# Adding an expert's down bias on VectorE from a broadcast row instead of by a matmul, with a new order of the early work

**Trace summary.** The page is one execution under the profiler, slowest core; times in us unless marked ns, Lnnn a source line. Parts: engine busy times, 40 slices in busy tenths (PEclk is TensorE's granted clock), DMA queues, the critical chain, the costliest instruction groups (busy, mean ns, idle before and its releaser), DMA issues.

```text
span 178.2 us, 3692 instructions; the slowest of 8 cores (174.3 to 178.2 us)
## 1 busy us (share of the span) xinstructions
PE 164.1 (92%) x1167; PEld 139.6 (78%) x1167; DVE 85.6 (48%) x206; ACT 86.3 (48%) x213; POOL 66.3 (37%) x89
## 2 busy tenths in 40 slices
PE   1594999999999888999999999999999999999992
PEld 1352875766888885487999999999999999999961
DVE  0174387755545548856434254675243432452422
ACT  3036254566542556885542645374355554743310
POOL 1035025588752144670050504533354155234000
PEclk9999799999999999999999999999999999999999
DMA  3999506923617720000186787966776688200001
GB/s 49 264 264 286 170 0 207 408 98 80 279 44 313 248 105 0 6 0 0 30 328 229 234 290 309 295 230 212 325 249 220 258 343 256 97 4 0 0 0 52
DMA packets 4337, 30.22 MB, mean 170 GB/s; under 512 B 496, under 2 KB 1152, under 8 KB 2144
## 3 DMA queue, kind: packets, MB, share of 16 engines
q1 hardware_dynamic: 4032, 29.48, 47.5%
q10 hardware_dynamic: 288, 0.52, 1.1%
HBM read 29.77 MB, written 0.23 MB: 168 GB/s over the span
## 4 chain that ended last, share of the span: by engine, by line
PE 85%; DMA 7%; ACT 2%; DVE 2%; issue 1%; POOL 1%; SPq 0%; DVEq 0%; ACTq 0%; POOLq 0%
PE banks L495 32%; PE banks L312 9%; PE banks L314 7%; PE banks L313 6%; PE banks L478 4%; PE banks L540 4%; DMA x_in<-in_x 4%; PE banks L372 4%; PE banks L450 3%; PE banks L405 3%; DMA ctxT<-in_ctxT 3%; PE banks L418 3%; PE banks L509 3%; PE banks L356 2%; PE banks L429 2%
## 5 line engine op out<-in xcount | busy, mean ns | idle before, releaser
L495 PE MATMUL banks<-slots,weights_raw 128*128 128x128 f32 x512 | 59.8, 275 | 0.3 <-ACT dispatch L648 0.3
L495 PEld LDWEIGHTS banks<-slots,weights_raw 128*128 128x128 f32 x512 | 59.1, 192 | 1.3 <-issue 0.9
L1221 POOL TENSOR_TENSOR down_halves<-weights_raw,down_halves 128x512 fp32r<-128x512 f32 x30 | 37.4, 1270 | 55.3 <-ACT down_halves L648 55.3
L1031 DVE SCALAR_TENSOR_TENSOR hidden<-banks,col_in,gate 128x128 f32<-128x128 f32 x64 | 18.0, 343 | 35.9 <-PE banks L495 35.9
L739 ACT ACTIVATE gate<-banks,col_in 128x128 f32<-128x128 f32 x64 | 18.3, 369 | 13.5 <-PE banks L495 13.3
L648 ACT ACTIVATE hidden_hi<-hidden 128x512 fp32r<-128x512 f32 x15 | 9.5, 631 | 28.4 <-DVE hidden L1031 28.4
L312 PE MATMUL banks<-down_halves,hidden_hi 128*128 128x256 f32 x60 | 18.5, 308 | 0.0
L313 PE MATMUL banks<-down_halves,hidden_hi 128*128 128x256 f32 x60 | 16.9, 282 | 0.0
L314 PE MATMUL banks<-down_halves,hidden_lo 128*128 128x256 f32 x60 | 16.9, 282 | 0.0
L648 ACT ACTIVATE down_halves<-weights_raw 128x1024 fp32r<-128x1024 f32 x15 | 15.7, 1049 | 0.1
L844 DVE TENSOR_TENSOR hidden_lo<-hidden,hidden_hi 128x512 fp32r<-128x512 f32 x15 | 10.3, 690 | 10.6 <-ACT hidden_hi L648 10.6
(11 more groups left out here) (124 smaller groups left out, 240.4 us busy)
## 6 DMA issues: line engine op xcount, KB each, us to landing
weights_raw<-in_experts SPq DMA_DIRECT2D x16, 1536.0 KB, 7.1
se_in<-in_slot_embeds SPq DMA_DIRECT2D x1, 1024.0 KB, 8.4
w_raw<-in_Wk ACTq DMA_DIRECT2D x2, 256.0 KB, 6.0
Wq_s<-in_Wq SPq DMA_DIRECT2D x1, 512.0 KB, 4.5
w_raw<-in_Wv SPq DMA_DIRECT2D x1, 512.0 KB, 5.6
Wo_s<-in_Wo SPq DMA_DIRECT2D x1, 512.0 KB, 7.6
ctxT<-in_ctxT SPq DMA_DIRECT2D x2, 188.0 KB, 5.5
ctxT<-in_ctxT SPq DMA_DIRECT2D x1, 376.0 KB, 5.3
```

The source lines that it names most:

```text
L495: mm = pe.matmul(dst[:, f * R:f * R + R], wraw[:, e % RING, first:first + P], expert_slots(c, e), start=c == 0, stop=c == DC - 1)
L1031: done = dve.scalar_tensor_tensor(out=hid[:, e % 2, f, :], in0=bank(GATE_UP_BANKS[UP])[:, f * R:f * R + R], scalar=bias_of(e, UP, f), in1= ...
L1221: done = pool.tensor_tensor(wd[:, e % DOWN_RING, 1, part], source, raw(wd[:, e % DOWN_RING, 0, part]), ALU.subtract)
```

**Timings so far.**

- median of 3 runs: 179.07 us (178.93 to 181.39)
- the profiled execution: 179.79 us, slowest core's span 178.2 us
- spans of the 8 cores: 174.3 to 178.2 us
- TensorE busy: 164.1 us (92%)
- VectorE, ScalarE, GpSimd busy: 85.6, 86.3, 66.3 us
- chain that ended last: PE 85%, DMA 7%, ACT 2%, DVE 2%

**Task.**

```python
# x (16,112,256), ctx (16,375,256); 8 heads of 64; 16 experts of 64 slots, F = 512
x = x + xattn(layernorm(x), ctx, Wq, Wk, Wv, Wo, bo)

def ffn(x, ...):                       # applied to layernorm(x), added to x
    x = layernorm(x, norm_g, norm_b)
    se = layernorm(slot_embeds, slot_g, slot_b) * scale
    logits = einsum('bnd,esd->bnes', x, se)
    dispatch = softmax(logits, axis=1)
    combine = softmax(logits.reshape(B, N, E * S), axis=-1)
    slots = einsum('bnd,bnes->besd', x, dispatch)
    gate = gelu(einsum('besd,edf->besf', slots, Wg) + bg[None, :, None, :])
    up = einsum('besd,edf->besf', slots, Wu) + bu[None, :, None, :]
    eout = einsum('besf,efo->beso', gate * up, Wd) + bd[None, :, None, :]
    return einsum('bns,bso->bno', combine, eout.reshape(B, E * S, 256))
```

**Modification.** The matmul with the bias, the tiles `pick`, `bd_in`, `bd_hi`, `bd_parts`, and the work on ScalarE and VectorE that made them are gone. With each expert's weights a second transfer brings that expert's bd row, repeated over 128 partitions (128 KB), to a ring of five places. VectorE alone moves both halves of the down product out of PSUM, adding the row; ScalarE's copy is gone. The reload of a ring place waits for VectorE's second output instead of the down product. The order of the early work, the bank table and the division of the moves between ScalarE and VectorE are new; the remainder of the second context's split goes from GpSimd to VectorE.

```diff
-    bd_in, bd_hi = own("bd_in", [3 * E, D]), own("bd_hi", [3 * E, D], F32R)
-    bd_parts, pick = own("bd_parts", [3 * E, D], F32R), own("pick", [3 * E, E], F32R)
+    bd_row = own("bd_row", [P, RING, D])
...
-        sp.dma_start(bd_in[:], bd).then_inc(s_bd_in, 16)
         def load_expert(e):
             sp.dma_start(wraw[:, e % RING, :], experts[e]).then_inc(s_wraw[e % RING], 16)
+            sp.dma_start(bd_row[:, e % RING, :], bd[e:e + 1, :].partition_broadcast(P)).then_inc(s_bd_row[e % RING], 16)
...
         for e in range(RING, E):
-            sp.wait_ge(s_dn_t, e - RING + 1)
+            sp.wait_ge(s_eo[1], e - RING + 1)
             load_expert(e)
...                                                       # in down(e)
-            if e == 0:
-                pe.wait_ge(s_bd, 2)
-                pe.wait_ge(s_pick, 1)
             dst = bank(DOWN_BANKS[e % 2])[:, 0:D]
-            pe.matmul(dst, pick[:, e:e + 1].to_broadcast([3 * E, P]), bd_parts[:], start=True, stop=False)
             if e < E - 1:
                 pe.wait_ge(s_wd_lo, e + 1)
                 pe.wait_ge(s_h_lo, e + 1)
                 product(dst, [
                     (h_hi[:, e % 2, f, :], h_lo[:, e % 2, f, :])
                     + tuple(wd[:, e % DOWN_RING, i, f * D:f * D + D] for i in range(2)) for f in range(FC)],
-                    first=False).then_inc(s_dn_t, 1)
+                    ).then_inc(s_dn_t, 1)
...                                                       # TensorE, ahead of the loop
         first_keys(0, 0)
         first_keys(0, 1)
-        first_keys(0, 2)
         first_keys(1, 0)
         first_keys(1, 1)
+        first_keys(0, 2)
+        first_keys(0, 3)
+        transpose_x()
         first_keys(1, 2)
-        transpose_x()
-        first_keys(0, 3)
         first_keys(1, 3)
+        project_q(0)
         project_k(2)
-        project_q(0)
-        project_v(0, 1)
         scores(0, 0)
         scores(0, 1)
+        project_k(1)
...                                                       # ScalarE
-        def output_first(e):
-            act.wait_ge(s_dn_t, e + 1)
-            need(act, s_cb[0], e // 2 - 1)
-            copy(eo_at(e, 0), bank(DOWN_BANKS[e % 2])[rows_of(0), 0:D]).then_inc(s_eo[0], 1)
...                                                       # VectorE
-        def output_second(e):
+        def outputs(e):
             dve.wait_ge(s_dn_t, e + 1)
-            need(dve, s_cb[1], e // 2 - 1)
-            dve.tensor_copy(eo_at(e, 1), bank(DOWN_BANKS[e % 2])[rows_of(1), 0:D]).then_inc(s_eo[1], 1)
+            dve.wait_ge(s_bd_row[e % RING], 16 * (e // RING + 1))
+            for b in range(B):
+                need(dve, s_cb[b], e // 2 - 1)
+                dve.tensor_tensor(eo_at(e, b), bank(DOWN_BANKS[e % 2])[rows_of(b), 0:D], bd_row[rows_of(b), e % RING, :],
+                                  ALU.add).then_inc(s_eo[b], 1)
...
         statistics_x()
+        context_lo(0)
         weight_lo(WK)
         norm_x()
-        context_lo(0)
-        move_keys(0, 0)
-        move_keys(0, 3)
+        context_lo(1)
+        move_keys(0, 2)
         weight_lo(WV)
...                                                       # GpSimd
         one_over_std_x()
-        context_lo(1)
         scale_gain()
...
-    shared["bd"] = np.concatenate([given["bd"]] * 3)
+    shared["bd"] = given["bd"]
```

More of the change, by code:

```diff
@@ L158, in build @@
     s_x_in, s_se_in, s_rows_in, s_cols_in = sem("x_loaded"), sem("se_loaded"), sem("rows_loaded"), sem("cols_loaded")
-    s_bd_in = sem("bd_loaded")
     s_w_hi, s_w_lo = [sem(f"w{w}_hi") for w in range(2)], [sem(f"w{w}_lo") for w in range(2)]
@@ L173, in build @@
     s_cmax, s_diag, s_lowered, s_cexp = (pair_of_sems(n) for n in ("col_max_s", "diagonal_s", "logits_lowered", "comb_exp"))
-    s_ones, s_bd_hi, s_bd, s_pick = sem("ones_ready"), sem("bd_rounded"), sem("bd_parts_ready"), sem("pick_ready")
+    s_ones = sem("ones_ready")
+    s_bd_row = [sem(f"bd_row{u}_loaded") for u in range(RING)]
     s_part, s_tot_t, s_cinv = sem("comb_parts"), sem("comb_total_t"), sem("comb_inv_s")
@@ L521, in down @@
                 first = 2 * PIECE + f * D
-                mm = pe.matmul(dst, hid[:, e % 2, f, :], wraw[:, e % RING, first:first + D], start=False,
+                mm = pe.matmul(dst, hid[:, e % 2, f, :], wraw[:, e % RING, first:first + D], start=f == 0,
                                stop=f == FC - 1)
@@ L545, in _ @@
         first_keys(0, 1)
-        first_keys(0, 2)
         first_keys(1, 0)
         first_keys(1, 1)
+        first_keys(0, 2)
+        first_keys(0, 3)
+        transpose_x()
         first_keys(1, 2)
-        transpose_x()
-        first_keys(0, 3)
         first_keys(1, 3)
+        project_q(0)
         project_k(2)
-        project_q(0)
-        project_v(0, 1)
         scores(0, 0)
         scores(0, 1)
+        project_k(1)
         project_q(1)
         project_k(0)
-        project_k(1)
         scores(0, 2)
-        project_v(0, 0)
+        project_v(1, 1)
         scores(0, 3)
-        project_v(1, 1)
+        project_v(0, 2)
+        project_v(1, 2)
         scores(1, 0)
+        project_k(3)
+        scores(1, 1)
+        transpose_probs(0, 0)
         transpose_probs(0, 1)
         transpose_probs(0, 2)
[L568 to L573, removed]
+        project_v(0, 1)
         scores(1, 2)
+        scores(1, 3)
+        project_v(1, 0)
         transpose_probs(0, 5)
[L576 to L579, removed]
+        project_v(0, 0)
         transpose_probs(1, 1)
-        attend_values(0, 1)
         transpose_probs(1, 0)
         transpose_probs(1, 2)
-        transpose_embeddings(0)
-        project_v(1, 0)
+        attend_values(0, 0)
+        transpose_probs(0, 3)
+        transpose_probs(0, 4)
+        transpose_embeddings(1)
         project_out(0, 0)
+        attend_values(0, 1)
         transpose_probs(1, 4)
-        transpose_probs(1, 5)
         transpose_probs(1, 3)
         project_out(0, 1)
+        transpose_probs(1, 5)
+        transpose_embeddings(0)
         attend_values(1, 0)
@@ L614, in _ @@
         gather_slots(1, 1)
-        transpose_dispatch(1, 1)
         spread_rowmax(1)
         project_hidden(0, GATE)
+        transpose_dispatch(1, 1)
         project_hidden(0, UP)
@@ L726, in combine_exps @@
             act.activation(lowered, lowered, ACT.Exp).then_inc(s_cexp[b], 1)
[L728 to L731, removed]
         def hidden_gate(e):
@@ L767, in _ @@
         act.dma_start(w_s[WK][:, 1, :], Wk[:, 1, :]).then_inc(s_k_in[1], 16)
+        context_hi(0)
         weight_hi(WK)
-        context_hi(0)
+        move_keys(0, 0)
+        move_keys(0, 1)
         context_hi(1)
-        move_keys(0, 1)
-        move_keys(0, 2)
         move_x()
         weight_hi(WV)
+        move_keys(0, 3)
+        move_queries(0)
         move_keys(1, 2)
-        move_queries(0)
-        round_biases()
         exps(0, 0)
+        move_queries(1)
         exps(0, 1)
+        move_keys(1, 0)
+        move_values(1, 1)
         exps(0, 2)
-        move_values(0, 0)
         exps(0, 3)
-        move_probs(0, 1)
-        move_probs(0, 2)
         move_keys(1, 3)
@@ L787, in _ @@
         exps(1, 1)
-        move_probs(0, 3)
[L789 to L793, removed]
+        move_values(0, 1)
+        exps(1, 2)
+        move_probs(0, 5)
+        exps(1, 3)
+        move_probs(1, 0)
+        move_probs(1, 1)
+        down_hi(0)
+        move_probs(0, 3)
+        move_embeddings(1)
         move_attended(0, 1)
-        move_embeddings(0)
-        move_values(1, 0)
-        down_hi(0)
         move_probs(1, 4)
-        move_attended(1, 0)
+        move_probs(1, 5)
+        move_attended(1, 1)
         move_x2(0)
@@ L807, in _ @@
         dispatch_exps(1, 1)
+        move_rowmax(0)
         move_slots(0, 1)
-        combine_exps(0, 0)
         down_hi(1)
         move_slots(0, 2)
+        combine_exps(0, 0)
+        move_slots(1, 0)
+        combine_exps(0, 1)
+        move_slots(0, 3)
         down_hi(2)
-        move_slots(1, 1)
-        move_dispatch(1, 1)
-        combine_exps(0, 1)
         combine_exps(1, 0)
@@ L821, in _ @@
         hidden_hi(1)
-        output_first(0)
         down_hi(3)
@@ L825, in _ @@
         hidden_hi(2)
-        output_first(1)
         hidden_gate(3)
         hidden_hi(3)
-        output_first(2)
         down_hi(4)
@@ L834, in _ @@
                 hidden_hi(e)
-            output_first(e - 1)
             if e + 1 < E - 1:
                 down_hi(e + 1)
-        output_first(E - 1)
     @block.vector
@@ L998, in move_dispatch @@
             dve.tensor_copy(half_of(disp[:, b, :], half), turn_bank("d", b, half, rows=N)).then_inc(s_dve_moved, 1)
[L1000 to L1006, removed]
         def ones_row():
@@ L1045, in _ @@
         ones_row()
         statistics_x()
+        context_lo(0)
         weight_lo(WK)
         norm_x()
-        context_lo(0)
-        move_keys(0, 0)
-        move_keys(0, 3)
+        context_lo(1)
+        move_keys(0, 2)
```

(69 more changed lines are left out.)

**Estimate beforehand.** TensorE was taken to bound the expert loop. From 179.1 us, 4.2 us went for bias matmuls and 1.3 us for the early order, and 0.2 us came back at the end: 173.8 us, range 171.2 to 176.4.

**Effect.** Faster: a run takes 4.4% less time than it did.

The kernel takes 171.4 us (median of 4 runs, 170.8 to 173.1) against 179.2 us: a ratio of 0.956, 95% interval 0.946 to 0.966. In a second comparison it took 170.2 us against 179.5 us, 0.950 (0.947 to 0.953). Ratios and intervals leave out executions that ran disturbed (the cores of one die at a lower granted clock, or the whole over 1.5% above the fastest), while medians count all, so the two can differ a little. The profiled execution took 170.84 us; its slowest core spans 169.3 us.

A forecast was written before the change was run, and what follows sets the result against it.

The forecast's parts named there:

- TensorE bounds the loop, and VectorE and DMA have room: Expert loop: TensorE busy 24.00 of 24 us; a second VectorE move and 8% more DMA bytes should not reach it.
- A bias matmul is worth 0.12 to 0.31 us, 4.2 us in all: Expert loop: removing 16 bias matmuls saves 1.9 us at 0.12 us each to 5.0 us at 0.31 us; 4.2 us taken.
- The strongest way to no gain: Excess stays with next matmul (1.9 us saved), early order loses 1 us, end 0.4 us: 178.6 us; chance within 2%: 0.21.
- The end costs 0.2 us, at most 0.4 us: Kernel's very end: the two output halves come one after the other instead of together, costing 0.2 us, at most 0.4 us.
- The early order wins 1.3 us net: Early stage: ending TensorE's 2.5 us wait for the second context's remainder wins 2 us, part given back at other waits.
- The sum: Whole kernel: 179.1 - 4.2 + 0.2 - 1.3 = 173.8 us, with chance 0.76 of over 2% faster.

**Why the prediction was right, with the main term half as large as it was.**

The main cause is the cost of the 16 bias matmuls of 48 rows, one per expert in a loop of matmuls of 128 rows. Taking out these 16 matmuls and nothing else brought 179.7 us to 171.3 us, 8.1 us of it by the loop's period (11.89 to 10.88 us for two experts, 0.51 us for each bias matmul); the whole change brought 179.2 us to 171.4 us. What the early order adds to this is small and not settled.

- **TensorE bounds the loop, and VectorE and DMA have room: right.** TensorE was busy 24.00 of 24 us before and after. VectorE's busy time rose from 9 to 12 us to 11 to 15 us, the DMA share to between 0.89 and 0.95, and TensorE waited for neither in the loop of the slowest core. One core of eight had a single wait of 0.9 us for an expert's weights, so the DMA room is nearly used up.
- **A bias matmul is worth 0.12 to 0.31 us, 4.2 us in all: too small, the step that missed.** Measured 0.51 us each, 8.1 us. The prediction read the 0.31 us at the bias matmul, in the chain of work that ended last, as the most that could go, and the 0.32 us at the first product matmul after it as excess that was there anyway. That excess was the second half of the same cost: with the bias matmul gone, this step fell to 0.12 us. Loads of stationary operands, which followed each other by 0.11 us among the product matmuls behind it, were 0.31 us apart into and out of the 48-row matmul. With the operands filled up with zeros to 128 rows the kernel took 173.3 us, and the matmul cost 0.12 us (from the loop's start to the span's end 95.5 us on the slowest core, against 93.5 us without it and 101.7 us with 48 rows; 2.0 / 16 is about 0.12). So the number of rows makes the cost. The Trainium skill, TensorEngine Tiling (Array Packing), section Tiling Modes, says: "Changing tiling mode (not just tile) drains the TensorE". The traces agree in so far as 48 rows between 128 rows cost 0.20 us extra on each side; that 48 rows are such a change of mode is an inference, which no row names.
- **The strongest way to no gain, that the excess over a plain step stays with the next matmul: it didn't come.** The excess left altogether.
- **The end costs 0.2 us, at most 0.4 us: 0.5 us came.** With the bias added by VectorE's two moves one after the other and the old early order kept, the kernel took 9.6 us from the last gate or up product to the end of the span, against 9.1 us with nothing but the bias matmuls taken out. The loop ahead of that took 84.4 us in both, so the moves cost nothing there.
- **The early order wins 1.3 us net: about right in size, not settled.** On one chip the whole change took 170.2 us and the same with the old early order 171.9 us; the ratios differ by 0.7%, 1.2 us, with intervals that overlap a little. TensorE's wait for the remainder of the second context, which the prediction put at 2.5 us, does go, and it had cost more than itself where the granted clock fell behind it. From the end of this wait to the first scores (line 372) the kernel before takes 22.02 - 16.25 = 5.77 us on core 3, where the clock fell, and 18.76 - 14.64 = 4.12 us on core 5, where it didn't. Both had waited 1.81 us. The prediction's sum has no term for these 1.6 us. Other waits took some back, as foreseen: the slowest core after waited 1.5 us for a key product to be moved, and 0.5 us of what the order won ahead of the loop is only a group of transposes that moved into it.
- **The sum.** 173.8 us was forecast with 171.2 to 176.4 us, and 171.4 us came, inside the range by 0.2 us; measured again, the whole change took 170.2 us, which lies below it. That the range held is luck: its width made up for a bias term that was short by 3.9 us. With the measured terms, 8.1 us for the bias matmuls less 0.5 us at the end is 7.6 us, and on the chip of that second measurement the change with the old early order won 7.5 us (179.45 to 171.91 us). On another chip it won 6.5 us (179.7 to 173.2 us); the scatter of the loop's start, 72.7 to 76.5 us over the cores before, is as large as such differences.

Timeline of the kernel before (start, duration, engine, line), core 3 and then core 5, the end of the wait and the first scores:

```profile
16.25 0.41 PE L312 MATMUL banks<-ctxT_hi,w_halves 128*128 128x376 f32 x1 [1.81 <-POOL ctxT_lo L1171]
22.02 1.52 PE L372 MATMUL banks<-kT,qT 64*112 64x376 f32 x8
```
```profile
14.64 0.41 PE L312 MATMUL banks<-ctxT_hi,w_halves 128*128 128x376 f32 x1 [1.81 <-POOL ctxT_lo L1171]
18.76 1.52 PE L372 MATMUL banks<-kT,qT 64*112 64x376 f32 x8
```

Windows of the kernel before on its slowest core, 14 to 22 us, where the clock falls (busy times with counts, and at the end granted clock, DMA share, GB/s):

```profile
14.00:18.00 4.00, 1.53 (x6) 1.24 (x5) 1.80 (x2) 2.61 (x5) 2.27 (x3) 0.87 0.96 296
18.00:22.00 4.00, 4.00 (x16) 3.66 (x16) 1.41 (x4) 1.03 (x2) 0.00 (x0) 0.70 0.59 173
```

the kernel before, core 5, where it didn't fall:

```profile
14.00:18.00 4.00, 3.36 (x18) 3.25 (x19) 1.96 (x4) 1.42 (x3) 0.74 (x3) 1.00 0.96 349
18.00:22.00 4.00, 4.00 (x21) 2.76 (x20) 3.62 (x8) 1.41 (x5) 1.41 (x2) 1.00 0.22 57
```

and the kernel after, core 1 (its slowest core, core 0, has 1.00 in both too):

```profile
14.00:18.00 4.00, 4.00 (x20) 3.19 (x20) 2.06 (x3) 2.58 (x5) 0.52 (x2) 1.00 0.97 310
18.00:22.00 4.00, 4.00 (x24) 3.24 (x21) 3.61 (x8) 1.54 (x5) 0.54 (x1) 1.00 0.42 112
```

**What to carry to other kernels.**

Price a matmul that doesn't fit its neighbours by the starts around it, not by its own row: take the time from the last plain step before it to the first plain step after it, and subtract what those neighbours cost among their like. A matmul of 48 rows in a stream of full ones was dear; other numbers of rows weren't tried. If such a matmul must stay, filling its operands with zero rows to 128 is a change of a few lines and gave here 3.6% of the kernel, against 4.7% for having no such matmul at all. A step of the chain just behind a suspect that is larger than its kin belongs to the suspect until shown otherwise.

**What the runs showed of the hardware.**

- A matmul of 48 rows among matmuls of 128 rows cost 0.51 us, one of 128 rows at the same place 0.12 us. The Trainium skill, TensorE: Matmul & The Clock Gate, section Why this matters for your kernels, gives a single matmul of 32 rows the same time as one of 128 rows. The records here show that for the own duration of a 48-row matmul (0.38 us, 0.36 us with 128 rows), but not for its place in a stream.
- Idle time of TensorE in the early stage was paid twice where the clock fell with it. In the profile before, the cores that waited 2.8, 2.47 and 1.81 us for the context's remainder (cores 6, 1 and 3) had granted clocks of 0.76, 0.70 and 0.62 between 18 and 22 us; these are means of time at 1.2 and at 2.4 GHz. The lower clock cost them 1.6 us for the same instructions (5.72 to 5.77 us instead of 4.12 us up to the first scores).
- The length of the wait alone doesn't say whether the clock falls: cores 2 and 5 waited 1.78 and 1.81 us and kept 1.00. On them the wait ended 1.6 us earlier than on core 3 (14.70 and 14.64 us against 16.25 us). The runs don't show what decides it.
- The cores where the clock fell began the loop at 76.1 to 76.5 us, cores 2 and 5 at 72.9 and 72.8 us. The clock explains 1.6 us of that; the rest is a longer wait or work that began later.
- Neither 128 KB of bias rows per expert nor a second move on VectorE held up TensorE in the loop of the slowest core, though weights took 9.8 us to land instead of 7.1 us before. With the bias matmuls out and no bias rows they took 7.9 us, so more than half of the rise goes with the rows. (Each is the median of the slowest core.)
